# GpSimd in place of ScalarE for the half-precision splits and both normalisations, in attention followed by a mixture of experts

### What does this kernel compute?

```python
def _layernorm(x, axis=-1, eps=1e-05):
    m = jnp.mean(x, axis=axis, keepdims=True)
    v = jnp.var(x, axis=axis, keepdims=True)
    return (x - m) / jnp.sqrt(v + eps)
...
q = (x @ Wq + bq).reshape(B, N, H, Dh).transpose(0, 2, 1, 3)
k = (x @ Wk + bk).reshape(B, N, H, Dh).transpose(0, 2, 1, 3)
v = k
attn = jnp.einsum('bhnd,bhmd->bhnm', q, k) * C ** (-0.5)
attn = jax.nn.softmax(attn, axis=-1)
out = jnp.einsum('bhnm,bhmd->bhnd', attn, v)
...
gate = jax.nn.softmax(flat_x @ w_gate.T, axis=-1)
topk_scores, topk_idx = jax.lax.top_k(gate, TOP_K)
h = jax.nn.gelu(jnp.einsum('td,edh->teh', flat_x, W1) + b1, approximate=False)
y = jnp.einsum('teh,ehd->ted', h, W2) + b2
out = jnp.einsum('ted,te->td', y, cw)
...
x = x + _L0_attn_ref(_layernorm(x, axis=-1), L0_attn_Wq, L0_attn_bq, L0_attn_Wk, L0_attn_bk)
x = x + _L0_ffn_ref(_layernorm(x, axis=-1), L0_ffn_w_gate, L0_ffn_W1, L0_ffn_b1, L0_ffn_W2, L0_ffn_b2)
```

### What was edited?

GpSimd takes over, for the batches behind the first: the f16 casts of k and q, the copy of v, and the application of the first normalisation. For all four batches it takes the application of the second normalisation and the f16 cast of the expert input. Its own low-part subtractions stay, now right behind the casts. The code that sets a column of q_aug to zero for batches 2 and 3 is new, and so is TensorE's wait for the copy of v.

```diff
@@ -491,13 +491,39 @@
             pool.memset(xg32[:, :, C:C + 1], float(8 * TOKS)).then_inc(s_zero, 1)
             pool.memset(kTm[:, 1, :, :, :], 0.0).then_inc(s_kTm, 1)
 
-            def lo_part(b, n):
-
-                pool.wait_ge(aug_hi, 5 * b + 2 * n + 1)
+            qv = qkf[:, :, 0:C].rearrange("p t (h d) -> p t h d", d=Dh)
+            kv = qkf[:, :, C:2 * C].rearrange("p t (h d) -> p t h d", d=Dh)
+
+            def split_k(b):
+
+                pool.wait_ge(misc_free, misc_no["pr", b, 1] + 1)
+                pool.tensor_copy(k_aug[:, :, :, 0:8], kv).then_inc(aug_hi, 1)
+                pool.tensor_copy(k_aug[:, :, :, 8:16], kv).then_inc(aug_hi, 1)
+                pool.wait_ge(aug_hi, 5 * b + 1)
+                pool.tensor_tensor(k_aug[:, :, :, 16:24], kv, k_aug[:, :, :, 0:8], ALU.subtract).then_inc(aug_lo, 1)
+
+            def split_q(b):
+
                 qb = q_aug[:, b % 2, :, :, :]
-                dst, hi, c0 = [(k_aug[:, :, :, 16:24], k_aug[:, :, :, 0:8], C), (qb[:, :, :, 8:16], qb[:, :, :, 0:8], 0)][n]
-                pool.tensor_tensor(dst, qkf[:, :, c0:c0 + C].rearrange("p t (h d) -> p t h d", d=Dh), hi,
-                                   ALU.subtract).then_inc(aug_lo, 1)
+                if b >= 2:
+                    pool.memset(qb[:, :, :, 24:25], 0.0)
+                pool.tensor_copy(qb[:, :, :, 0:8], qv).then_inc(aug_hi, 1)
+                pool.tensor_copy(qb[:, :, :, 16:24], qv).then_inc(aug_hi, 1)
+                pool.wait_ge(aug_hi, 5 * b + 3)
+                pool.tensor_tensor(qb[:, :, :, 8:16], qv, qb[:, :, :, 0:8], ALU.subtract).then_inc(aug_lo, 1)
+                pool.tensor_copy(v_aug[:, b % 2, :, :, 0:8], kv).then_inc(aug_hi, 1)
+
+            def ln_apply(b, ln):
+
+                pool.wait_ge(ln_rstd[ln], b + 1)
+                if ln == 1 and b >= 1:
+                    pool.wait_ge(misc_free, misc_no["x2", b - 1] + 1)
+                if ln == 0 and b >= 2:
+                    pool.wait_ge(misc_free, misc_no["x", b - 1] + 1)
+                src = x1[:, b, :, :] if ln else xt[:, b % 3, :, :]
+                for t in range(T):
+                    pool.tensor_scalar(xn[:, ln, t, :], src[:, t, :], rstd[:, ln, t:t + 1], shift[:, ln, t:t + 1],
+                                       ALU.mult, ALU.add).then_inc(ln_done[ln], 1)
 
             def rest_w1(i):
 
@@ -508,12 +534,16 @@
 
                 pool.wait_ge(s_b16, 1)
                 pool.wait_ge(s_wl, E)
-                pool.wait_ge(x2lo_done, 1)
+                pool.wait_ge(aug_hi, 5 * 3)
                 pool.tensor_tensor(b2p[32:33, :, :], bst[32:33, :, :], bst16[32:33, :, :], ALU.subtract).then_inc(s_bl, 1)
                 pool.wait_ge(s_bl, 1)
 
             def rest_x2(b):
 
+                pool.wait_ge(ln_done[1], T * (b + 1))
+                if b >= 1:
+                    pool.wait_ge(scat, 16 * 2 * T * b)
+                pool.tensor_copy(x2s[:, :, 0:C], xn[:, 1, :, :]).then_inc(x2hi_done, 1)
                 pool.wait_ge(x2hi_done, b + 1)
                 pool.tensor_tensor(x2s[:, :, C:2 * C], xn[:, 1, :, :], x2s[:, :, 0:C], ALU.subtract).then_inc(x2lo_done, 1)
 
@@ -545,11 +575,13 @@
                     scatter(b, k)
 
             inv_sqrt(1, 0)
+            ln_apply(1, 0)
             for i in range(3):
                 rest_w1(i)
-            lo_part(1, 0)
-            lo_part(1, 1)
+            split_k(1)
+            split_q(1)
             inv_sqrt(2, 0)
+            ln_apply(2, 0)
             add_out(0, 0)
             for i in range(3, 6):
                 rest_w1(i)
@@ -560,21 +592,23 @@
             for b in range(1, B):
                 add_out(b - 1, 3)
                 inv_sqrt(b - 1, 1)
+                ln_apply(b - 1, 1)
                 if b < B - 1:
-                    lo_part(b + 1, 0)
+                    split_k(b + 1)
                 rest_x2(b - 1)
+                if b < B - 1:
+                    split_q(b + 1)
                 if b == 1:
                     rest_bias()
-                if b < B - 1:
-                    lo_part(b + 1, 1)
-                if b == 1:
                     inv_sqrt(3, 0)
+                    ln_apply(3, 0)
                 scatter_all(b - 1)
                 for g in range(3):
                     add_out(b, g)
 
             add_out(3, 3)
             inv_sqrt(3, 1)
+            ln_apply(3, 1)
             rest_x2(3)
             scatter_all(3)
             for gq in range(NF * NQ):
@@ -585,17 +619,14 @@
             qv = qkf[:, :, 0:C].rearrange("p t (h d) -> p t h d", d=Dh)
             kv = qkf[:, :, C:2 * C].rearrange("p t (h d) -> p t h d", d=Dh)
 
-            def hi_part(b, n):
-
-                if b == 0:
-                    act.wait_ge(qk_done, 2)
-                else:
-                    act.wait_ge(misc_free, misc_no["pr", b, 1] + 1)
-                if b == 0 and n < 4:
+            def hi_part(n):
+
+                act.wait_ge(qk_done, 2)
+                if n < 4:
                     act.wait_ge(s_aug0, 3)
-                if b == 0 and n == 4:
+                if n == 4:
                     act.wait_ge(s_aug_v, 1)
-                qb, vb = q_aug[:, b % 2, :, :, :], v_aug[:, b % 2, :, :, :]
+                qb, vb = q_aug[:, 0, :, :, :], v_aug[:, 0, :, :, :]
                 dst, src = [(k_aug[:, :, :, 0:8], kv), (k_aug[:, :, :, 8:16], kv), (qb[:, :, :, 0:8], qv),
                             (qb[:, :, :, 16:24], qv), (vb[:, :, :, 0:8], kv)][n]
                 act.activation(dst, src, ACT.Copy).then_inc(aug_hi, 1)
@@ -624,27 +655,16 @@
                 act.activation(qT0[:, b % 2, 2 * n:2 * n + 2, :].rearrange("p g n -> p (g n)"), MISC16,
                                ACT.Copy).then_inc(misc_free, 1)
 
-            def ln_apply(b, ln):
-
-                act.wait_ge(ln_rstd[ln], b + 1)
-                if ln == 1 and b >= 1:
-                    act.wait_ge(x2lo_done, b)
-                    act.wait_ge(x2hi_done, b)
-                src = x1[:, b, :, :] if ln else xt[:, b % 3, :, :]
-                for t in range(T):
-                    act.activation(xn[:, ln, t, :], src[:, t, :], ACT.Identity, scale=rstd[:, ln, t:t + 1],
-                                   bias=shift[:, ln, t:t + 1]).then_inc(ln_done[ln], 1)
-
             def take_qr(b, g):
 
                 act.wait_ge(misc_full, misc_no["qr", b, g] + 1)
                 act.activation(qT1[:, g % 2, :], MISC16[:, 0:N], ACT.Copy).then_inc(misc_free, 1)
 
             for n in range(4):
-                hi_part(0, n)
+                hi_part(n)
             for n in range(2):
                 first_kT(n)
-            hi_part(0, 4)
+            hi_part(4)
             act.wait_ge(misc_full, misc_no["rows",] + 1)
             act.activation(cols[:, :], MISC[:, 0:E], ACT.Copy).then_inc(s_bh, 1)
             act.activation(b1_all, MISC[:, E:NROW].rearrange("p (e c) -> p e c", c=HC), ACT.Copy, scale=WSCALE).then_inc(misc_free, 1)
@@ -682,10 +702,6 @@
 
                 act.wait_ge(misc_full, misc_no["x2", b] + 1)
                 act.activation(x2f[:, :], MISC[:, :], ACT.Copy).then_inc(misc_free, 1)
-                act.wait_ge(ln_done[1], T * (b + 1))
-                if b >= 1:
-                    act.wait_ge(scat, 16 * 2 * T * b)
-                act.activation(x2s[:, :, 0:C], xn[:, 1, :, :], ACT.Copy).then_inc(x2hi_done, 1)
 
             def take_logits(b):
 
@@ -760,15 +776,6 @@
                         weights(b, s, 1)
                     for job in misc_of_slot(b, s):
                         empty_misc(job)
-                    if b == 0 and s in (5, 6, 7) or b in (1, 2) and s in (4, 5, 6):
-                        for n in ((0, 1), (2, 3), (4,))[s - (5 if b == 0 else 4)]:
-                            hi_part(b + 1, n)
-                    if b == 0 and s == 1:
-                        ln_apply(1, 0)
-                    if b <= 1 and s == 8:
-                        ln_apply(b + 2, 0)
-                    if b >= 1 and s == 4:
-                        ln_apply(b - 1, 1)
                     if b == 0 and s in W_SLOTS:
                         split_w1(W_SLOTS.index(s))
                     if b == 0 and s >= 14:
@@ -784,8 +791,6 @@
                         gelu(v)
                     for job in misc_of_step(b, i):
                         empty_misc(job)
-                    if i == 2:
-                        ln_apply(b, 1)
                     if i == 6:
                         gate_exp(b)
                     for v in todo[i - LAG - 1:i - LAG] if i > LAG else []:
@@ -1248,6 +1253,8 @@
                 g, c = s // 4, s % 4
                 if c == 0 and u >= 4:
                     pe.wait_ge(av_done, u // 4)
+                if s == 0:
+                    pe.wait_ge(aug_hi, 5 * (b + 1))
                 pe.wait_ge(exp_done, 2 * u + 2)
                 for j in range(4):
                     last = pe.matmul(AV[32 * j:32 * j + 32, :], v_aug[:, b % 2, c, 4 * g + j, :],
```

### What did one profiled run look like?

One profiled execution on the slowest core, in us unless ns is written; L12 is line 12 of the kernel. 1 busy time (PEld: TensorE's weight loads), 2 busy tenths in 40 slices (PEclk: granted clock), 3 DMA queues, 4 the chain that ended last, 5 costly groups with the idle time before them and its releaser, 6 DMA issues.

```text
span 382.9 us, 7406 instructions
## 1 busy us (share of the span) xinstructions
PE 325.4 (85%) x2476; PEld 169.1 (44%) x2476; DVE 260.8 (68%) x665; ACT 245.5 (64%) x340; POOL 138.8 (36%) x154
## 2 busy tenths in 40 slices
PE   5777889799988989998898989999989999999800
PEld 2502323222322423342333322323579999999800
DVE  5496789577778789786689988785347644448204
ACT  1406868989859886657886566868857656555400
POOL 4993203212015105402200711103621777775550
PEclk9657999999999999999999999999999999999955
DMA  4989201100010100000110151000143778788114
GB/s 126 335 215 202 50 0 30 27 2 0 0 30 0 41 18 30 28 1 2 27 29 0 51 174 56 2 0 16 48 150 124 240 250 257 237 258 298 63 46 159
DMA packets 32839, 34.67 MB, mean 91 GB/s; under 512 B 3098, under 2 KB 23618, under 8 KB 32804
## 3 DMA queue, kind: packets, MB, share of 16 engines
q1 hardware_dynamic: 30308, 29.06, 26.1%
q0 software_dynamic: 2496, 5.15, 4.1%
HBM read 10.69 MB, written 9.25 MB: 52 GB/s over the span
## 4 chain that ended last, share of the span: by engine, by line
PE 54%; DVE 24%; ACT 9%; issue 6%; DMA 3%; POOL 1%; SPq 0%; POOLq 0%; DVEq 0%; ACTq 0%
DVE q_aug L855 14%; PE AV L1253 11%; PE ST L1325 10%; PE SM L1206 9%; PE ST L1241 7%; ACT probs L753 3%; PE ST L1307 3%; PE ST L1308 2%; PE ST L1309 2%; DVE q_aug L862 2%; DMA bqk<-L_attn_bk 2%; ACT xn L635 2%; ACT qT L641 2%; DVE stats L809 2%; PE MISC L1261 2%
## 5 line engine op out<-in xcount | busy, mean ns | idle before, releaser
L855 DVE TENSOR_REDUCE q_aug<-SM 128x1 f16<-128x512 f32 x240 | 153.5, 688 | 45.2 <-PE SM L1206 44.2
L753 ACT ACTIVATE probs<-ST 128x1024 f32<-128x1024 f32 x128 | 125.7, 1024 | 39.2 <-PE ST L1241 38.9
L1206 PE MATMUL SM<-kTm,qT 128*128 128x512 f16 x240 | 84.0, 388 | 14.9 <-DVE q_aug L855 9.7
L1241 PE MATMUL ST<-qT,kTm 128*128 128x512 f16 x256 | 76.2, 383 | 5.0 <-ACT qT L641 4.9
L1253 PE MATMUL AV<-probs,v_aug 128*32 128x512 f32 x512 | 68.2, 605 | 2.1 <-ACT avs L745 2.0
L1206 PEld LDWEIGHTS SM<-kTm,qT 128*128 128x128 f16 x240 | 19.8, 97 | 95.8 <-DVE q_aug L855 86.0
L528 POOL DMA_INDIRECT xs<-x2s,pos x32 | 31.5, 986 | 83.8 <-DVE pos L968 75.3
L1007 DVE TENSOR_TENSOR w<-ST,wblk 128x512 f32<-128x512 f32 x46 | 31.7, 691 | 37.5 <-PE ST L1309 34.9
L538 POOL DMA_INDIRECT yt<-w,dest x46 | 44.7, 972 | 20.1 <-issue 12.8
L665 ACT ACTIVATE w<-w 128x512 f32<-128x512 f32 x46 | 29.0, 630 | 35.0 <-DVE w L1007 32.2
L1325 PE MATMUL ST<-w 128*128 x368 | 50.9, 282 | 0.0
(11 more groups left out here) (166 smaller groups left out, 367.3 us busy)
## 6 DMA issues: line engine op xcount, KB each, us to landing
wblk<-wpk SPq DMA_DIRECT2D x46, 258.0 KB, 2.6
xg<-xs SPq DMA_DIRECT2D x10, 260.0 KB
xs<-xg SPq DMA_DIRECT2D x4, 520.0 KB, 9.2
w<-L_ffn_W SPq DMA_DIRECT2D x1, 2048.0 KB, 11.6
kTm<-kT SPq DMA_DIRECT2D x32, 64.0 KB, 2.0
probs<-yt SPq DMA_DIRECT2D x4, 512.0 KB, 4.8
xt<-L_attn_x SPq DMA_DIRECT2D x4, 256.0 KB, 6.4
out<-x SPq DMA_DIRECT2D x4, 256.0 KB
```

What stands on the lines that cost most here:

```text
L753: act.activation(probs[:, n % 4, :, :], ST[:, n % 2, :, :], ACT.Exp, scale=SCALE).then_inc(exp_done, 1)
L855: dve.tensor_reduce(q_aug[:, b % 2, m % 4, m // 4, 24:25], SM[m % 2][:, :], AX.X, ALU.max, negate=True).then_inc(sm_max, 1)
L1206: pe.matmul(SM[m % 2][:, :], qT0[:, b % 2, h // 4, P * (m % 4):P * (m % 4) + P], kTm[:, b % 2, h // 4, h % 4, :], start=True, stop=True).t ...
L1241: mm = pe.matmul(ST[:, n % 2, k % 2, :], kTm[:, b % 2, g, k, P * c:P * c + P], qT1[:, g % 2, :], start=True, stop=True)
```

### How long did it take before?

| | before |
|---|---|
| median of 3 executions | 385.55 us (384.42 to 386.39) |
| the profiled execution, its own time | 384.67 us |
| span of the profiled execution | 382.9 us |
| mean granted TensorE clock | 0.949 of full speed |
| busy: TensorE / VectorE / ScalarE / GpSimd | 325.4 / 260.8 / 245.5 / 138.8 us |

### Did it help?

The kernel now needs 0.56% less time.

In twenty executions of each kernel the changed one takes 383.23 us (380.38 to 384.72) and the one before 385.23 us (382.99 to 389.1): ratio 0.9944, 95% interval 0.9921 to 0.9968, so 2.0 us or 0.56% faster. In two later comparisons the same pair gave 0.9901 (0.9868 to 0.9934) and 0.9879 (0.9826 to 0.9931). Over all its executions in this study the changed kernel has a median of 382.44 us (35) and the one before 385.61 us (52), 3.2 us apart.

A forecast was written before the change was run, and what follows sets the result against it. ScalarE was taken to bound slots holding preparation work, TensorE with VectorE close behind. Gains of 0.8 (up to 2), 0.5, 0.5, 0.8 and 0.3 to 0.5 us, summed as 3 to 4.5, led to 382.0 us, range 378.5 to 385.2.

The forecast's parts named there:

- The direction and the mechanism: In attention, ScalarE sets the slots holding preparation work, TensorE with VectorE close behind; moving work makes the kernel faster, chance 0.70.
- the sum of the terms: Over the whole kernel, the gains expected from the single places together, given as 3 to 4.5 us.
- the normalisation ahead of batch 3: At 131.69 us, in a slot of 4.75 us against 3.27 one batch later; about 0.8 of its 1.5 us should return.
- the last part: Batch 3 and the first expert steps, expected to give 0.3 to 0.5 us.
- The part of batch 0: Stretch 53.5 to 81.9 us: TensorE's 24.81 busy us need 27.6, gaining 0.8 us, up to 2 if busy time holds waits.
- The 90% taken from another stretch: TensorE's busy share in the stretch without moved work, ScalarE at 66%, used as TensorE's pace for 53.5 to 81.9 us.
- Batches 1 and 2: Preparation slots in attention, 111.6 to 123.6 us for the first: a gain of 0.5 us in each batch.
- TensorE is at 91% already: In 111.6 to 123.6 us, TensorE's busy share was taken to leave little room, so 0.5 us was counted there.
- Batch 3 and the first expert steps: Late attention and start of the expert blocks: a gain of 0.3 to 0.5 us.
- The prices on GpSimd: Estimated 0.65 us per 128x512 cast and 0.3 to 0.45 us per 128x128 normalisation, some 8 us per batch.
- The strongest way to the other side: GpSimd's serial chain at 1.5 times estimates; TensorE waits about 1.5 us per batch and in first expert steps; 388 us.

### Why was the prediction right, and where its terms were not?

The cause of the outcome: ScalarE held TensorE up in only three places, the group of slots of batch 0 that holds slot 8, and slots 4 to 6 of batches 1 and 2. These became shorter by 1.6 to 1.8, 1.3 and 1.2 us, and together they are the 4.1 us by which the attention stretch became shorter (244.47 to 240.37 us, from ScalarE's first copy of transposed q rows to its last eviction of AV). Everywhere else a loop of TensorE and VectorE's row maxima already set the pace, so the rest of the 18.4 us taken from ScalarE turned into idle time. Of the 1.3 us in batch 1, only 0.7 are ScalarE's. The other 0.6 come from a small VectorE instruction that is held until a GpSimd subtraction of 2.12 us ends: it took 1.19 us before and 0.62 after, because the change moved that subtraction in time. With the casts and the copy alone moved it was still held for 1.19 us, and the group of slots fell from 16.64 to 15.95 us only.

- The direction and the mechanism held: ScalarE sets the slots where it holds preparation work, TensorE with VectorE follow close behind. With the normalisations alone moved, the attention stretch was 240.44 us, the whole gain; with the casts and the copy alone, 242.07 us. The gains, 4.0 and 2.4 us, don't add up to the 4.1 us of both, since the loop takes over once enough is gone. With the row maxima over half of the keys, 0.27 us less for each, the attention stretch of the changed kernel shrank by 14.9 us and the kernel took 367.29 us: it is the loop that sets its attention.
- The forecast time, 382.0 us, is 1.2 us below the measured 383.23 us, which lies within its range (378.5 to 385.2); the sum of the terms, given as 3 to 4.5 us (as listed they add up to 2.9 to 4.3), fits the attention stretch of the traces better than the median of the first twenty executions (2.0 us). Over all executions in the study, medians are 3.2 us apart. That the sum fits is in part luck: batches 1 and 2 gave 1.5 us more than they were given, and the 1.1 to 1.3 us set down for the normalisation ahead of batch 3 and for the last part did not come.
- The part of batch 0 was given 0.8 us, up to 2 if TensorE's busy time held waits; it gave 1.6 to 1.8 us, by where it is cut. TensorE's 24.02 busy us stand in 25.60 us, a share of 94%; before it was 24.15 in 27.40. The 90% taken from another stretch as its ceiling were too low.
- Batches 1 and 2 were given 0.5 us each; they gave 1.27 and 1.22 us. The step that failed is "TensorE is at 91% already": the busy share there held waits. With the same 89 recorded instructions and the same clock (1.00), TensorE's busy time in these groups fell from 14.46 to 13.94 and from 14.44 to 13.88 us. The chain of waits showed it plainly: cast, normalisation and eviction in a row on ScalarE, 2.6 us with TensorE behind them. In batch 2, where no such VectorE instruction is held, ScalarE's part is the whole 1.22 us; in batch 1 it is 0.69, and the held instruction has no term in the prediction.
- The normalisation ahead of batch 3 was given 0.8 us; it gave 0.04 us. The step that failed compared its slot (4.75 us from exponential to exponential) with the same slot one batch later (3.27 us). But ScalarE's start in a slot isn't the loop's: counted from one copy of q rows to the next, the group of four slots took 15.07 us before and 15.03 after, and the group's chain ran over TensorE, VectorE and an exponential with a copy of transposed q behind it, never over the normalisation. With the shorter row maxima, where the loop is faster, the same group gave 0.3 us.
- Batch 3 and the first expert steps were given 0.3 to 0.5 us of gain; they gave none, and up to 0.2 us was lost in the first expert steps. TensorE's transposes of the normalised input wait for xn on either engine; from the last eviction of AV to the gelu behind them it is 10.87 us before and 10.93 to 11.06 in five profiles of the changed kernel. GpSimd's four instructions take 1.74 us, ScalarE's 1.65.
- The prices on GpSimd were right: 0.65 us for a cast of 128x512 measured 0.61, 0.3 to 0.45 us for a normalisation of 128x128 measured 0.44. The strongest way to the other side, TensorE waiting for GpSimd's serial chain, did not occur inside attention: with nearly all of the moved work left out, only one of the four parts of the stretch looked at changed. It became 0.45 us shorter, through the held instruction of VectorE and not through the chain. In the first expert steps TensorE does wait for the chain: with the work left out they were 0.7 us shorter (10.38 us), but ScalarE had cost about as much there.
- What separates the five profiled executions of the changed kernel lies outside of attention. In them the attention stretch was 240.17 to 240.37 us, while the part ahead of it was 29.60 to 31.06 us and the part behind it 109.20 to 110.92 us. In the longest, a bias landed 6.89 us after its issue, and rows for the expert blocks came late. In the one profile of the kernel before, the part behind was 108.93 us, so the change may lengthen it; one profile does not show that. Why the first twenty executions show a gain of only 2.0 us is not settled. The intervals of all three comparisons (0.9921 to 0.9968, 0.9868 to 0.9934, 0.9826 to 0.9931) share 0.9921 to 0.9931, and nine of the first twenty executions of the changed kernel had a mean granted clock of 0.94 or less (383.39 to 384.72 us). The median of the other eleven is 381.70 us. None of the nine was profiled, so whether the change brings such executions about stays open.

### What carries over to other kernels?

When work is moved off an engine, look for the places where the chain of waits runs over that engine and count only those; the busy share of its neighbour says little about room, since it can hold waits. Moving half of the work may give all of the gain: take first the part that stands in a row with the instruction that the others wait for (here a normalisation ahead of an eviction). When a stretch changes, look also for instructions whose length changed: a shift in time on one engine can hold, or free, an instruction on another. Compare a slot between two kernels at an instruction of the loop that sets the pace, not at one of the engine that was relieved.

### What did the runs show of the hardware?

GpSimd is about as fast as ScalarE at these shapes: a cast of 128x512 from f32 to f16 takes 0.61 us (ScalarE 0.63), four normalisations of 128x128 take 1.74 us (ScalarE 1.64). A subtraction of 128x512 with two inputs takes 1.16 us, and GpSimd needs it in the same chain.

VectorE's small tensor_scalar on SBUF (128x4, f32) takes 0.17 us alone, but ended with GpSimd's 2.12 us subtraction, to 0.04 us, wherever it started during it. It took 1.19 us in the kernel before, 0.62 in the changed one, 0.40 with the normalisations alone moved, 1.19 with the casts alone, and 1.95 in the changed kernel with short row maxima. The group of slots of batch 1 around it is 14.92 us where the instruction isn't held (with nearly all of the moved work left out); in the three kernels with moved work it is 15.37, 15.15 and 15.95 us, that is 14.92 plus the excess over 0.17 us (0.45, 0.23 and 1.02), to 0.01 us. So this wait lay in the loop and cost its full length. The Trainium skill, SBUF — State Buffer, section "Who interferes with whom", says that GpSimd shares a pair of SBUF ports with VectorE, that VectorE's tensor_scalar can enter a mode that needs this pair, and that the one that comes second "fully blocks" until the other is done. The trace of the changed kernel agrees: 120.42 + 0.62 us is 121.04, and GpSimd's instruction ended at 118.89 + 2.12 = 121.01 us. The same section of the Trainium skill has tensor_reduce as never contending on this chip. The traces agree: the row maxima, which read PSUM, took 688 ns on average before and after, with 23.2 us more work on GpSimd.
